# Forty-two of 65 weight blocks read in plain float32, with a ring of ten buffers

## The chip, the cores and the metric
The kernel runs on all 8 cores of one Trainium2 chip. Each core works alone on 2 of the 16 batch entries (128 rows of 512 numbers); nothing is exchanged. The metric is the device time of the slowest core, in microseconds (us). TensorE is called PE below (its weight loads PEld), VectorE DVE, ScalarE ACT, GpSimd POOL, and the engine that issues most transfers SP.

## The reference
The input is x of (16, 64, 512) and a context of the same shape, all float32. Four attention layers and four feed-forward layers follow in turn, each added to x after a layer norm of x:

```
x = x + L0_xattn(ln(x), ctx)     # one head of 512, rmsnorm of q, k and ctx, biases
x = x + L0_ffn(ln(x))            # base matrix, 28 experts of rank 8, top 2
x = x + L1_xattn(ln(x), ctx)     # 32 query heads, 8 key heads of 128, rotary, mask
x = x + L1_ffn(ln(x))            # 4-bit weights with scales, bias
x = x + L2_xattn(ln(x), ctx)     # 32 and 8 heads, rmsnorm of q and k, mask
x = x + L2_ffn(ln(x))            # 4 experts of rank 16, top 2
x = x + L3_xattn(ln(x), ctx)     # 32 and 4 heads, keys from ctx and x
x = x + L3_ffn(ln(x))            # base, bias, 8 experts mixed through cores
```

An attention layer is: q = x Wq, k = ctx Wk, v = ctx Wv, softmax(q k' scale + mask) v, times Wo.

## The kernel before
**Blocks.** Each large matrix is cut into blocks of 512 x 512 numbers (1 MB, laid out as 128 x 2048). There are 65 of them in the order `STREAM`: those of L0, k and v of L1, v of L2 around the F0 base, then for each of L1, L2, L3 eight query blocks and eight output blocks interleaved (`layer_blocks`: step i has q of group i and, from step 4, o of group i-4; twelve steps), with k of the next layer and the feed-forward bases F1 and F3 between. 64 come from memory; F1 is built on DVE from nibbles and scales.

**A block on PE.** `stream` multiplies a block in three parts. ACT copies the raw block to a rounded form, fp32r (`w_hi`, L377, two halves of 1024 columns). DVE and POOL subtract it from the raw block and so make the low part (`w_lo`; DVE L691, POOL L349; `low_shares` says who takes which columns). PE then runs 4 matmuls high by high (L1050), 4 high by low of the weights (L1037), and 4 low by high (L1043): 12 of 512 columns. The left sides, x, ctx and the attention outputs (`xT`, `cT`, `oT`), are cut into high and low too. Raw blocks have 5 buffers (`RAW`) and are loaded by SP when both subtractions of the block 5 before are done; the split forms have 4 (`SPLIT`).

**A group of heads.** One step of a layer handles four query heads. The query block gives 128 x 512 in a bank; DVE makes its rows (`rope` in L1, `norm_heads` in L2, `copy_rows` in L3), PE turns them (`turn_rows`, L1118), ACT copies them (`qT`). `scores`: in L1 and L2 PE computes them transposed, keys by queries (L1236), ACT copies them to `st_sb`, PE turns them back (L1279); in L3 they are computed straight, in 64-column tiles (L1228). DVE subtracts the maximum, ACT takes the exponent, DVE divides by the sum (`probs`, L935), PE turns probs (`turn_probs`, L1259), ACT copies (`pT`). `output` multiplies values by pT (L1249); in L1 and L2 the values of the two batch entries lie in 128 rows with zeros for the other entry. ACT and DVE make `oT` high and low (`high_o`, `low_o`), and the output block of the group is added in `sum_bank`. The parts lag each other: q turned one step later, scores two, probs turned three, output four.

**Between layers.** DVE adds the bank to x (`add_sum`), normalises (`layer_norm`), PE turns x (`turn_x`), ACT and DVE make the forms of x.

**Order.** All is written out by hand: each engine has one list of instructions and executes it in order, waiting on semaphores. There is no planner. SP issues the loads in order of use, the small tables and rows between the blocks (L291 to L328).

Of the kernel before, what the change touches and what calls it, by code (L numbers as in the profile page):

```python
# [23 lines left out]
P = 128  # L24
# [3 lines left out]
KC = D // P  # L28
# [32 lines left out]

def layer_blocks(lay):

    out = []
    for i in range(STEPS):
        if i < GROUPS:
            out.append((lay, "q", i))
        if lay == "L3" and i == 0:
            out += [("L3", "k", "x"), ("L3", "v", "x")]
        if 0 <= i - LAG_O:  # L70
            out.append((lay, "o", i - LAG_O))
# [4 lines left out]
STREAM = [("L0", "q"), ("L0", "k"), ("L1", "k", 0), ("L1", "k", 1), ("L1", "v", 0), ("L1", "v", 1)]  # L76
STREAM += [("L2", "v", 0), ("F0", "base"), ("L2", "v", 1)] + layer_blocks("L1")
# [11 lines left out]
RAW, SPLIT = 5, 4  # L89
AHEAD = 3  # L90
# [7 lines left out]
for f_, before_ in (("F0", ("L2", "v", 0)), ("F2", ("L3", "k", "ctx")), ("F3", ("L3", "q", GROUPS - 1))):  # L98
    DENSE.insert(DENSE.index(before_) + 1, (f_, "gate"))

SPLIT_PHASES = [0, 1, 2, 3, 4, 6, 7]
GATE_PHASES = [FFNS[f_].phase for f_ in GATES]

TURNS = [("x", 0), ("L0", "q"), ("L0", "k"), ("L1", "k", 0), ("L1", "k", 1), ("x", 1), ("x", 2)]
# [12 lines left out]
TRANSPOSED = GROUP_USES["L1"] + GROUP_USES["L2"]  # L117
OUTS = GROUP_USES["L1"] + GROUP_USES["L2"] + GROUP_USES["L3"]
SUMS = ["L0", "F0", "L1", "F1", "L2", "F2", "L3", "F3"]


def build(nc, a, out):
    with ExitStack() as ctx:
# [6 lines left out]
        bank = [ctx.enter_context(nc.psum_tensor(f"bank{i}", [P, 512], F32)) for i in range(8)]  # L130
        dense_bank, turn_bank, score_bank, pt_bank, o_bank, sum_bank = bank[0:2], bank[2], bank[3], bank[4], bank[5:7], bank[7]
# [5 lines left out]
        raw = [sb(f"w_raw{i}", BLOCK) for i in range(RAW)]  # L137
        split = [[sb(f"w_{p}{i}", BLOCK, F32R) for p in ("hi", "lo")] for i in range(SPLIT)]
# [5 lines left out]
        bq_row, bk_row, fn_row = sb("bq_row", D), sb("bk_row", D), sb("fn_row", D)  # L144
        m1, m2 = sb("m1", 4 * S), sb("m2", 4 * S)
        up = {"F0": sb("up_F0", 2 * D), "F2": sb("up_F2", D), "F3": sb("up_F3", D)}
# [3 lines left out]
        squares = rope_b  # L150

        kT = [sb(f"kT{i}", NKV) for i in range(2)]
        v = [sb(f"v{i}", BPC * NKV) for i in range(2)]
        qT = [sb(f"qT{i}", GH * P) for i in range(2)]
        s_sb = sb("s_sb", 512)
        st_sb = sb("st_sb", 2 * P)
        probs = [sb(f"probs{i}", 512) for i in range(2)]
        pT = [sb(f"pT{i}", 512) for i in range(2)]
        oT = [[sb(f"oT_{p}{i}", GH * P, F32R)[:, :].rearrange("p (h r) -> p h r", h=GH) for p in ("hi", "lo")] for i in range(2)]
# [17 lines left out]
        eps5, eps6 = small[:, 9:10], small[:, 10:11]  # L177
# [1240 lines left out]
```

## Time and profile before
| | |
|---|---|
| median of 3 runs | 395.91 us (395.71 to 397.19) |
| span of the profiled execution, slowest of 8 cores | 395.5 us; the other cores from 386.0 us |
| PE, PEld, DVE, ACT, POOL busy | 310.5, 227.6, 320.6, 213.9, 200.7 us |
| mean granted clock of PE on this core | 0.916 |
| read from memory | 72.16 MB, 183 GB/s over the span |

The profiled execution is the one that all rows come from: it is 395.5 us from its first instruction to its last, and the median of the runs is 0.4 us more. A busy share is an average over the span; a core's time is set by whichever wait ends last in each stage, so the stages are to be read one by one. Matmuls overlap in the rows (one starts before the one before has ended), so their pace is read from starts, not from durations.

### The profile page before, as it was taken

How to read it: one execution, taken by the hardware profiler on the slowest of the kernel's cores; microseconds unless marked ns; L12 is line 12 of the kernel's file. 1: busy time of each engine (PE TensorE's matmuls, PEld its weight loads, DVE VectorE, ACT ScalarE, POOL GpSimd, SP SyncE). 2: the span in 40 equal slices, each digit the busy share in tenths (PEclk: the TensorE clock that was granted, in tenths of full speed). 3: DMA queues.
4: the chain of work that ended last, by engine and by line, in shares of the span. 5: the costliest groups of instructions: out<-in, count | busy, mean ns of one | idle time of the engine just before them, and what ended most of it. 6: DMA issues, size and time to landing. Idle time of an engine off the chain costs nothing.

```text
span 395.5 us, 4301 instructions; the slowest of 8 cores (386.0 to 395.5 us)
## 1 busy us (share of the span) xinstructions
PE 310.5 (79%) x1400; PEld 227.6 (58%) x1400; DVE 320.6 (81%) x389; ACT 213.9 (54%) x353; POOL 200.7 (51%) x81
## 2 busy tenths in 40 slices
PE   2568876949957876978878696688699599995996
PEld 1447554626735644756555574466568478774774
DVE  2549789799999999957789999989549987999742
ACT  3564584726624644447577565654358456752722
POOL 4244254953656744553427355548029947555331
PEclk9996998979989898889999898989599989997999
DMA  7899999987253235254556262555534983560000
GB/s 175 236 264 297 306 321 270 320 296 254 106 190 133 104 126 194 109 167 165 207 205 210 110 239 94 236 227 181 197 108 161 290 293 114 209 212 2 0 0 27
DMA packets 12677, 72.69 MB, mean 184 GB/s; under 512 B 1792, under 2 KB 2688, under 8 KB 4464
## 3 DMA queue, kind: packets, MB, share of 16 engines
q1 hardware_dynamic: 12512, 72.36, 54.9%
q8 instruction: 11, 0.18, 0.2%
q14 instruction: 10, 0.08, 0.1%
q10 hardware_dynamic: 144, 0.07, 0.1%
HBM read 72.16 MB, written 0.26 MB: 183 GB/s over the span
## 4 chain that ended last, share of the span: by engine, by line
DVE 45%; PE 28%; issue 15%; DMA 6%; ACT 5%; SPq 1%; DVEq 0%; ACTq 0%
DVE w_lo L691 20%; PE bank L1037 6%; PE bank L1050 6%; PE bank L1043 6%; DMA small<-in_qkw 6%; DVE probs L935 2%; DVE small L917 2%; DVE s_sb L918 2%; DVE oT_lo L924 2%; DVE small L929 2%; PE bank L1118 2%; DVE rope_a L744 2%; PE bank L1249 2%; PE bank L1228 1%; DVE s_sb L913 1%
## 5 line engine op out<-in xcount | busy, mean ns | idle before, releaser
L349 POOL TENSOR_TENSOR w_lo<-w_raw,w_hi 128x1152 fp32r<-128x1152 f32 (+1 forms) x65 | 187.9, 2899 | 158.9 <-ACT w_hi L377 158.4
L691 DVE TENSOR_TENSOR w_lo<-w_raw,w_hi 128x896 fp32r<-128x896 f32 (+1 forms) x65 | 149.1, 2300 | 6.0 <-ACT w_hi L377 5.3
L377 ACT ACTIVATE w_hi<-w_raw 128x1024 fp32r<-128x1024 f32 x130 | 131.9, 1051 | 7.9 <-DMA w_raw<-in_w 7.9
L480 ACT ACTIVATE s_sb<-s_sb 128x256 f32<-128x256 f32 (+1 forms) x24 | 11.7, 488 | 63.9 <-DVE s_sb L918 63.9
L1050 PE MATMUL bank<-w_hi,xT_hi 128*128 128x512 f32 x120 | 41.5, 471 | 1.3 <-ACT xT_hi L424 1.0
L1043 PE MATMUL bank<-w_hi,xT_lo 128*128 128x512 f32 x120 | 39.0, 422 | 0.0
L1043 PE MATMUL bank<-w_hi,oT_lo 128*128 128x512 f32 x100 | 32.5, 451 | 7.2 <-DVE oT_lo L924 7.2
L1037 PE MATMUL bank<-w_lo,xT_hi 128*128 128x512 f32 x120 | 35.7, 422 | 1.2 <-DVE w_lo L691 1.1
L1037 PE MATMUL bank<-w_lo,oT_hi 128*128 128x512 f32 x100 | 30.7, 423 | 4.8 <-DVE w_lo L691 4.2
L1050 PE MATMUL bank<-w_hi,oT_hi 128*128 128x512 f32 x100 | 30.6, 429 | 4.2 <-ACT oT_hi L505 4.2
L1118 PE MATMUL bank<-identity,rows 128*128 128x128 f32 x128 | 21.5, 294 | 11.7 <-DVE rows L751 5.8
L1249 PE MATMUL bank<-pT,v 128*128 128x256 f32 x96 | 28.7, 427 | 2.1 <-ACT pT L491 2.1
L1037 PEld LDWEIGHTS bank<-w_lo,xT_hi 128*128 128x128 f32 x120 | 24.4, 206 | 8.4 <-DVE w_lo L691 3.2
L435 ACT ACTIVATE qT<-bank 128x512 f32<-128x512 f32 x25 | 14.9, 596 | 25.5 <-PE bank L1118 25.5
L1043 PEld LDWEIGHTS bank<-w_hi,xT_lo 128*128 128x128 f32 x120 | 22.7, 198 | 10.3 <-issue 6.2
L1050 PEld LDWEIGHTS bank<-w_hi,xT_hi 128*128 128x128 f32 x120 | 24.4, 215 | 7.1 <-issue 2.1
L1043 PEld LDWEIGHTS bank<-w_hi,oT_lo 128*128 128x128 f32 x100 | 19.8, 206 | 14.6 <-DVE oT_lo L924 8.2
L1118 PEld LDWEIGHTS bank<-identity,rows 128*128 128x128 f32 x128 | 16.2, 151 | 16.7 <-DVE rows L751 6.5
L1037 PEld LDWEIGHTS bank<-w_lo,oT_hi 128*128 128x128 f32 x100 | 19.2, 199 | 10.9 <-DVE w_lo L691 5.4
L393 ACT ACTIVATE small<-small 128x1 f32<-128x1 f32 (+1 forms) x21 | 6.2, 296 | 35.1 <-DVE small L709 26.5
L1249 PEld LDWEIGHTS bank<-pT,v 128*128 128x128 f32 x96 | 20.3, 215 | 7.4 <-ACT pT L491 3.5
L1050 PEld LDWEIGHTS bank<-w_hi,oT_hi 128*128 128x128 f32 x100 | 17.8, 198 | 8.7 <-issue 6.2
(133 smaller groups left out, 433.2 us busy)
## 6 DMA issues: line engine op xcount, KB each, us to landing
w_raw<-in_w SPq DMA_DIRECT2D x64, 1024.0 KB, 5.9
packed<-in_packed SPq DMA_DIRECT2D x1, 512.0 KB, 16.2
up_F<-in_upF SPq DMA_DIRECT2D x2, 256.0 KB, 8.3
gate_w<-in_gF SPq DMA_DIRECT2D x1, 504.0 KB, 20.0
up_F<-in_upF SPq DMA_DIRECT2D x1, 448.0 KB, 21.3
x<-in_x SPq DMA_DIRECT2D x1, 256.0 KB, 3.3
l_rows<-in_ctx SPq DMA_DIRECT2D x1, 256.0 KB, 3.5
fn_row<-in_fn SPq DMA_DIRECT2D x1, 256.0 KB, 10.9
```

The source lines that it names most:

```text
L349: nc.gpsimd.tensor_tensor(lo[:, share], raw[n % RAW][:, share], hi[:, share].bitcast(F32), ALU.subtract).then_inc(w_lo_pool, 1)
L377: nc.scalar.activation(split[n % SPLIT][0][:, half], raw[n % RAW][:, half], ACT.Copy).then_inc(w_hi, 1)
L435: nc.scalar.activation(dst, src, ACT.Copy, scale=scale).then_inc(turn_free, 1)
L480: nc.scalar.activation(sv, sv, ACT.Exp, scale=scale).then_inc(s_exp, 1)
L691: nc.vector.tensor_tensor(lo[:, share], raw[n % RAW][:, share], hi[:, share].bitcast(F32), ALU.subtract).then_inc(w_lo_dve, 1)
L744: nc.vector.tensor_tensor(heads(rope_a[:, :]), src, table(C_COS, HD), ALU.mult)
L917: chain(nc.vector.tensor_reduce(mx, src, AX_X, ALU.max))
L1037: yield nc.tensor.matmul(dst, lhs(c)[0], wlo[:, c, :], start=False, stop=last and not low and c == KC - 1)
L1043: yield nc.tensor.matmul(dst, lhs(c)[1], whi[:, c, :], start=False, stop=last and bool(low) and c == KC - 1)
L1050: nc.tensor.matmul(dst, lhs(c)[0], whi[:, c, :], start=first and c == 0, stop=False)
L1118: ins = nc.tensor.transpose(dst, part, ident)
L1249: ins_ = nc.tensor.matmul(o_bank[n % 2][:, b * 256:(b + 1) * 256], of_b, p_[:, b * 256:(b + 1) * 256] if wide else p_[:, 0:256], start=Tru ...
```

## The change
- `native(block)` names the blocks that are used as loaded: 42 of 65. Their matmuls are plain float32 (`stream_raw`), 4 a block, with x, ctx and oT in plain float32 on the left. Split are: L1 q 4 to 7, L2 k, q 4 to 7 and o 4 to 6, L3 k and v of ctx, q 4 to 7 and o 4 to 7 (23).
- Raw blocks lie in a ring of ten buffers; a low half is written over its raw block in place, high halves have four buffers of their own. SP reloads a buffer when the block ten before has been used by PE.
- GpSimd makes no low halves; DVE makes them whole (2048 columns). POOL keeps five rotary additions and two bias additions.
- Scores of L1 and L2 come straight from 64-column tiles as in L3 (here with 64 keys); the transposed form, its copy and the turning back go.
- p by v in L1 and L2 takes the 64 rows of each batch entry instead of 128 rows with zeros. The two batch halves of a group lie in two banks (`o_banks`), one pair for all groups.
- L0's rows (norm weights and biases) come in one load of 6 rows on ACT's queue and are spread over the partitions, or turned, by PE. L0's k norm and features are rearranged so that the feature scale is applied after the matmul.
- L2's v blocks move from before L1 to steps 1 and 2 of L2; small loads are issued later; the F1 scales and nibbles are made in steps 4 to 7.
- ACT's and DVE's lists in L2 and L3 are reordered; the output parts of the tail stand one matmul into the output block instead of three parts later (`ahead[1]` for `ahead[3]`).

```diff
+RING, HIGH = 10, 4
+PLAIN_QUERIES = 4
+SPLIT_OUTPUTS = {"L1": (), "L2": (4, 5, 6), "L3": (4, 5, 6, 7)}
+def native(block):
+    if block[1] == "q":
+        return block[0] == "L0" or block[2] < PLAIN_QUERIES
+    if block[1] == "o":
+        return block[2] not in SPLIT_OUTPUTS[block[0]]
+    return block[1] == "base" or block[2:] == ("x",) or block[0] in ("L0", "L1") or block[:2] == ("L2", "v")
...
-                if n >= RAW:
-                    sp.wait_ge(w_lo_dve, n - RAW + 1)
-                    sp.wait_ge(w_lo_pool, n - RAW + 1)
+                if n >= RING:
+                    sp.wait_ge(*used(n - RING))
...
+                dve.wait_ge(w_hi, 2 * m + 2)
+                nc.vector.tensor_tensor(low_area(n), ring[n % RING][:, :], high_area(n).bitcast(F32), ALU.subtract).then_inc(w_lo, 1)
...
+            def stream_raw(dst, n, lhs, first, last, between={}, ready=None):
+                w = by_chunk(ring[n % RING][:, :])
+                pe.wait_ge(*((f1_ready, 4) if n == F1_BLOCK else (loaded[n % RING], 16 * slot_loads(n))))
+                for c in range(KC):
+                    if ready:
+                        ready(c)
+                    ins = nc.tensor.matmul(dst, lhs(c), w[:, c, :], start=first and c == 0, stop=last and c == KC - 1)
+                    if c in between:
+                        between[c]()
...
-                            for b in range(BPC):
-                                rows_, at = (1 - b) * S, g * P + (1 - b) * S
-                                ins_ = nc.tensor.matmul(score_bank[rows_:rows_ + S, 2 * P:4 * P], kT[LAYERS.index(lay)][:, at:at + S],
-                                                       q[:, b * 256:(b + 1) * 256], start=True, stop=True)
-                            ins_.then_inc(st_full, 1)
+                            for j in range(4):
+                                b = 1 - j % 2
+                                at, of_q = g * P + (1 - b) * S, b * 256 + (j // 2) * P
+                                for h in range(2):
+                                    ins_ = nc.tensor.matmul(score_bank[h * S:(h + 1) * S, j * S:(j + 1) * S], q[:, of_q + h * S:of_q + (h + 1) * S],
+                                                           kT[LAYERS.index(lay)][:, at:at + S], start=True, stop=True)
+                            ins_.then_inc(s_full, 1)
...
-                        if n >= 2:
-                            pe.wait_ge(o_lo, n - 1)
+                        if n >= 1:
+                            last = OUTS[n - 1]
+                            pe.wait_ge(*((o_lo, nth(SPLIT_OUTS, last)) if last in SPLIT_OUTS else (o_copied, n)))
```

## Rows read from the trace of the kernel before

**Rows 1.** The page: busy time and share of the span, then DMA in 40 slices.

```profile
PE 310.5 (79%) x1400; PEld 227.6 (58%) x1400; DVE 320.6 (81%) x389; ACT 213.9 (54%) x353; POOL 200.7 (51%) x81
...
DMA  7899999987253235254556262555534983560000
GB/s 175 236 264 297 306 321 270 320 296 254 106 190 133 104 126 194 109 167 165 207 205 210 110 239 94 236 227 181 197 108 161 290 293 114 209 212 2 0 0 27
```

**Rows 2.** Busy time by stretch: stages, then two windows of the head.

```profile
core 6: us, PE busy (x) PEld busy (x) DVE busy (x) ACT busy (x) POOL busy (x), PEclk, DMA share, GB/s
0.00:67.00 67.00, 43.31 (x169) 31.01 (x169) 43.93 (x59) 36.26 (x63) 28.36 (x20) 0.94 0.93 267
67.00:169.00 102.00, 80.42 (x333) 57.54 (x332) 95.09 (x114) 51.93 (x79) 56.83 (x21) 0.89 0.53 184
169.00:184.00 15.00, 12.34 (x53) 9.75 (x54) 9.14 (x17) 10.05 (x21) 8.35 (x4) 0.89 0.51 182
184.00:275.00 91.00, 73.89 (x321) 51.26 (x319) 82.00 (x90) 55.72 (x98) 46.41 (x18) 0.94 0.52 188
275.00:289.00 14.00, 8.43 (x29) 6.21 (x27) 8.03 (x20) 4.27 (x10) 1.70 (x2) 0.63 0.44 153
289.00:383.00 94.00, 83.42 (x462) 65.92 (x461) 78.02 (x83) 53.12 (x74) 57.78 (x18) 0.95 0.43 146
383.00:395.50 12.50, 8.70 (x41) 5.87 (x39) 4.37 (x11) 2.57 (x10) 1.27 (x1) 0.95 0.06 21
...
20.00:30.00 10.00, 5.83 (x24) 3.83 (x22) 4.69 (x5) 6.38 (x12) 5.03 (x3) 0.95 0.95 271
30.00:40.00 10.00, 9.33 (x37) 7.76 (x38) 9.44 (x14) 4.57 (x6) 4.73 (x4) 0.71 0.99 294
```

**Rows 3.** The costliest groups: line, engine, operation, busy us, mean ns, idle before.

```profile
L349 POOL TENSOR_TENSOR w_lo<-w_raw,w_hi 128x1152 fp32r<-128x1152 f32 (+1 forms) x65 | 187.9, 2899 | 158.9 <-ACT w_hi L377 158.4
L691 DVE TENSOR_TENSOR w_lo<-w_raw,w_hi 128x896 fp32r<-128x896 f32 (+1 forms) x65 | 149.1, 2300 | 6.0 <-ACT w_hi L377 5.3
L377 ACT ACTIVATE w_hi<-w_raw 128x1024 fp32r<-128x1024 f32 x130 | 131.9, 1051 | 7.9 <-DMA w_raw<-in_w 7.9
```

**Rows 4.** The chain in order of time, late in L3: start us, us, what.

```profile
369.36 1.02 PE bank L1228 x16
...
371.52 0.44 PE bank L1259 x4
...
373.83 0.86 PE bank L1249 x4
...
382.95 2.75 PE bank L1172 x12
```

**Rows 5.** PE's timeline in L1: starts of two successive query blocks.

```profile
94.03 1.28 PE L1050 MATMUL bank<-w_hi,xT_hi 128*128 128x512 f32 x4
...
102.12 1.28 PE L1050 MATMUL bank<-w_hi,xT_hi 128*128 128x512 f32 x4
```

**Rows 6.** DVE's timeline: low halves of 1408 and 896 columns.

```profile
23.81 1.62 DVE L691 TENSOR_TENSOR w_lo<-w_raw,w_hi 128x1408 fp32r<-128x1408 f32 x1
...
341.58 3.55 DVE L691 TENSOR_TENSOR w_lo<-w_raw,w_hi 128x896 fp32r<-128x896 f32 x1
...
370.64 1.08 DVE L691 TENSOR_TENSOR w_lo<-w_raw,w_hi 128x896 fp32r<-128x896 f32 x1
```

**Rows 7.** Groups of PE and PEld by form, plain float32 operands.

```profile
L1165 PE MATMUL bank<-up_F,pT 112*128 112x512 f32 x4 | 2.0, 611 | 0.6 <-ACT pT L491 0.6
...
L1249 PEld LDWEIGHTS bank<-pT,v 128*128 128x128 f32 x96 | 20.3, 215 | 7.4 <-ACT pT L491 3.5
```

**Rows 8.** The chain in the head, and the first block of L1 in PE's timeline.

```profile
5.83 22.21 DMA small<-in_qkw
...
67.25 2.05 PE L1050 MATMUL bank<-w_hi,xT_hi 128*128 128x512 f32 x4
```

**Rows 9.** Waits of all engines: engine line <- releaser, us in total, times, longest.

```profile
ACT s_sb L480 <- DVE s_sb L918: 63.9, 19, 6.7
```

More of the change, by code:

```diff
@@ L69, in layer_blocks @@
             out += [("L3", "k", "x"), ("L3", "v", "x")]
+        if lay == "L2" and i in VALUE_STEPS:
+            out.append(("L2", "v", VALUE_STEPS.index(i)))
         if 0 <= i - LAG_O:
@@ L136, in build @@
         xT, cT = [[sb(f"{n}_{p}", KC * P, F32R)[:, :].rearrange("p (c r) -> p c r", c=KC) for p in ("hi", "lo")] for n in ("xT", "cT")]
-        raw = [sb(f"w_raw{i}", BLOCK) for i in range(RAW)]
-        split = [[sb(f"w_{p}{i}", BLOCK, F32R) for p in ("hi", "lo")] for i in range(SPLIT)]
+        ring, low = [], []
+        for i in range(RING):
+            with nc.sbuf_tensor(f"w_ring{i}", [P, BLOCK], F32) as loaded_block:
+                ring.append(loaded_block)
+            low.append(sb(f"w_low{i}", BLOCK, F32R))
+        high = [sb(f"w_high{i}", BLOCK, F32R) for i in range(HIGH)]
         l0_rows = sb("l0_rows", 2 * D)
@@ L212, in slot_loads @@
         def slot_loads(n):
-            return len([m for m in range(n + 1) if m % RAW == n % RAW and m != F1_BLOCK])
+            return len([m for m in range(n + 1) if m % RING == n % RING and m != F1_BLOCK])
         def at(*block_):
@@ L235, in build, with high_area, low_area, by_chunk @@
         HALVES = [slice(0, BLOCK // 2), slice(BLOCK // 2, BLOCK)]
[L237 to L245 removed]
+        def high_area(n):
+            return high[SPLITTED.index(STREAM[n]) % HIGH][:, :]
+        def low_area(n):
+            return low[n % RING][:, :]
+        def by_chunk(area):
+            return area.rearrange("p (c n) -> p c n", c=KC)
         def heads(ap):
@@ L421, in high_x @@
             def high_x(phase):
-                for j in range(2):
-                    src = x_turned(phase, j)
-                    nc.scalar.activation(by_half(xT[0], j), src, ACT.Copy).then_inc(x_hi, 1)
+                act.wait_ge(*plain_x_ready(phase, 1))
+                nc.scalar.activation(xT[0], turned(x32), ACT.Copy).then_inc(x_hi, 1)
             def plain_x(phase):
@@ L429, in plain_x @@
                     src = x_turned(phase, j)
-                    ins = nc.scalar.activation(by_half(turned(x32), j), src, ACT.Copy)
-                    ins.then_inc(turn_free if phase == F2.phase and j else x_plain, 1)
+                    dst = xT32 if phase == 0 else turned(x32)
+                    nc.scalar.activation(by_half(dst, j), src, ACT.Copy).then_inc(turn_free if j else x_plain, 1)
             def copy_turned(use, dst, src, scale=1.0):
@@ new lines, in _ @@
+            nc.vector.tensor_tensor(cT[1], cT32, cT[0].bitcast(F32), ALU.subtract).then_inc(ctx_lo, 1)
+            use = ("L0", "k")
+            k_rows = rows_of(use)
+            dve.wait_ge(bk_copied, 1)
+            dve.wait_ge(dense_full, nth(DENSE, use))
+            nc.vector.scalar_tensor_tensor(out=k_rows, in0=dense_bank[DENSE.index(use) % 2][:, :], scalar=feat_r, in1=bk_row,
+                                           op0=ALU.mult, op1=ALU.add).then_inc(k_biased, 1)
+            dve.wait_ge(k_biased, 1)
```

655 lines of the change are left out of this document (308 added, 347 removed).

## The prediction
> **What bounds the kernel now.** I read four views. The totals and slices [rows 1]: no engine is full (DVE 81%, PE 79%), and the DMA slices are at 9 only until about 65 us, then 2 to 6. The table by stages [rows 2] tells why: until 67 us the DMA engines are 93% busy at 267 GB/s, and in the L1 stage (67 to 169) DVE is busy 95.1 of 102 us, in L2 82.0 of 91. The chain of waits has `w_lo` on DVE as its longest line, and the costliest groups [rows 3] price it: 149.1 us on DVE, 187.9 on POOL and 131.9 on ACT go into cutting 65 weight blocks into a high and a low half. The two subtractions also hurt each other: one of 896 columns takes 1.08 us alone and 3.55 us while POOL runs its own [rows 6]. So there are three regimes: a head fed by DMA, L1 and L2 paced by DVE, and L3, the nearest to PE's pace, with 83.4 us PE busy in 94.
>
> **Blocks in plain float32.** A split block is 12 fp32r matmuls of 512 columns; twelve such follow each other in 2.75 us, 0.229 each. A plain float32 matmul is shown as two instructions, and four instructions of 256 columns take 0.86 us, so 0.43 for 512 columns [rows 4]. A plain block (4 matmuls, 8 instructions of 512) is 8 x 0.43 = 3.43 us. PE pays 0.68 us more for each of the 42 plain blocks of 65: +28.6 us of PE work. That is the price. What goes:
> - ACT: 130 halves of 1.05 us become 46, -88 us. The copies of x and ctx are about as many as before.
> - POOL: all 187.9 us.
> - DVE: 149.1 us become 23 whole subtractions of 2048 columns with POOL quiet. From 1.08 us at 896 and 1.62 at 1408 columns [rows 6] I get 2.3 each, 53 us; the bound above is POOL's presence (3.55 x 2048/896 = 8.1 us), which its idleness rules out. With 17 of 24 low outputs (0.7 us each, as every DVE pass over 512 columns) gone as well, DVE falls from 320.6 to about 212, less where ops of the groups ran beside POOL: 200 to 212.
>
> DVE is then no longer the slowest in any layer, PE is, and the cost of the blocks, hidden behind DVE today, is exposed. So I sum PE by stage.
>
> **Attention steps.** An L1 step that waits for little runs from 94.03 to 102.12 [rows 5]: 8.09 us, 5.50 of it two blocks, so 2.6 for the rest (queries turned, scores, scores turned back, probs turned, p by v). The change drops the turning back with an ACT copy behind it. It makes scores from 16 instructions of 64 columns; sixteen of 128 take 1.02 [rows 4], and half of that is 0.51. p by v in 64 rows may run as two halves side by side (0.43 instead of 0.86), or lose this in switching. Bounds for the rest: 1.5 to 2.8 (nothing won, something lost); I take 2.1, nearer the row than its half, as the sixteen of 128 take 1.02 us where the pace of 0.215 for 256 columns, two tiles side by side, makes 16 x 0.107 / 2 = 0.85 due: going over to small tiles costs something that doesn't shrink with them. A rule speaks against the small tiles: by the Trainium skill, TensorEngine Tiling (Array Packing), Instruction Overhead, each matmul has about 60 cycles of overhead and one should not tile a side that is already small. By it 64 columns would cost the same as now and no less, so the rest would be 2.3 and the sum 3 us more; the 1.02 against 0.85 leans its way.
>
> **Head, now 67 us.** Two blocks (L2 v) leave it, and six small loads and three broadcasts of bias rows leave the queue (the table `qkw` took 22.21 us to land and held the chain [rows 8]); the rows come at once on ACT's queue and PE spreads them. The first three slices of 9.9 us move 175, 236 and 264 GB/s [rows 1], so 6.7 MB have landed at 30 us, and the stretch from 30 to 40 moves 294 [rows 2]. F0's block is the 7.5th MB, so 32.5 us; L1 v1 the 9th, 37.7; the first query block the 10th, 41. PE needs 7 x 3.43 = 24 us for its blocks, less than DMA needs to bring them, so loads still pace the first 33 us. Then F0 (to 36.5), its experts (38.5), L1 v1 with the normalisation beside it, and x turned: L1 starts at about 46. -21 us, of which two blocks (6.9) reappear in L2.
>
> **L1.** 12 plain and 4 split: 41.2 + 11.0 + 8 x 2.1 (16.8) = 69. Idle I put at 8: the first blocks after a wait run slow (four matmuls 2.05 us at 67.25 [rows 8], about 2.0 when the clock is up for eight), and the last groups form a chain scores, exp, probs, p by v. DVE: of its 95.1 us here 19 low halves are 19 x 2.3 = 44; the other 51 (groups, ropes, F1's weight) stay, six whole low halves add 14: 65, below 77, so DVE hides; where that cover fails (steps 4 to 7, with F1's nibbles and scales in them) rival 3 begins. ACT has 52 and loses more than it gains. DMA: the fullest step takes 2.1 MB in 8.3 us, 253 GB/s, below the 294 shown and with ten buffers ahead. SP now waits for a block's last matmul before it reloads its buffer, and m1, m2, the F1 weight's inputs and `up` stand behind such waits; with ten blocks between load and use they come some 40 us before they are needed or soon after, and I cost that at nothing. 77 instead of 102: -25.
>
> **L1 to L2**: the same chain; F1 plain +0.7, x and its plain copy as before, low half of x off the path: 16 instead of 15, +1.
>
> **L2.** 11 plain (two moved here) and 7 split: 37.7 + 19.3 + 17.2 = 74, idle 8: 83 with rounding, instead of 91: -8. **L2 to L3** stays at 14.
>
> **L3.** 10 plain and 9 split with L3 v: 34.3 + 24.8 = 59; the rest of a step is scores 1.02, p by v 0.86, two times four transposes at 0.44 [rows 4] and 0.2 between them: 3.0, x 8 = 24. Together 83, idle 8: 91 instead of 94, -3. This is the stage where PE's price eats nearly all.
>
> **End**: F3's block plain, +0.7, a little waiting in it: 13.5 instead of 12.5, +1.
>
> Sum: 46 + 77 + 16 + 83 + 14 + 91 + 13.5 = 340.5. The profiled execution is 395.5 long and the median of the runs 395.9, 0.4 above. I add 1 for things left out (ten-buffer waits, three row matmuls of 0.86): **342 us**, 0.864 of before. Own range 333 to 352.
>
> **Rivals.**
> 1. The steps stay paced by hand-overs. One pair of banks now holds all outputs of a group (before: one bank a group, two in turn), so each output waits for the copy of the one before; DVE and ACT are in-order, and ACT's exponent in L2 and L3 stands behind two copies. Speaks for it: ACT's exponent waited 63.9 us in 19 waits for DVE's shift [rows 9], and POOL's absence doesn't shorten that. Against: a slack of a whole step lies between the parts. At 1 us in each of 24 steps less 4 hidden: +20, 362 us.
> 2. Fewer waits keep the clock up: 0.89 to 0.95 in the layers and 0.63 from 275 to 289 [rows 2]. At full clock, and 3 idle instead of 8 a layer: -15, 327 us.
> 3. The head gains (-21, as above) and the layers nothing but the few us of L2 v's cover, because F1's weight, the ropes and whole low halves fall into steps that PE makes short, so DVE sets L1 as before: 395.9 - 21 = 375 us.
> 4. Slower than before: the weight loads of plain float32 no longer hide, so its 512-column matmuls don't run one behind the other. The only ones of this width in the trace average 611 ns an instruction [rows 7], latency in it, in place of 427. If that were their pace, a plain block costs 8 x 0.18 = 1.5 us more, 42 of them 62, the time 404. It decides from 0.16 us an instruction on (54 us / 336). Against it: 256 columns keep 0.215 an instruction with a load of 215 ns [rows 7] beside each, and 512 columns have twice the time to hide it.
>
> A rule speaks for rival 4: by the Trainium skill, TensorE: Matmul & The Clock Gate, Weight-path perf modes, the fast weight load is off when the input is FP32. A load there is columns / 1.2 ns, 107 for 128; eight a block standing open would be an estimate of 36 us more, 378 in all. The trace speaks against an open load at 256 columns.
>
> **Chances.** Forecast (333 to 352) 0.55; rival 1 0.22; rival 2 0.13; rival 3 0.05; rival 4 0.04, and 0.01 that gains and losses cancel. Range for 8 in 10: 325 to 364. Within 0.5% (about what a measurement can tell from no change) 0.01, slower 0.04, faster 0.95.
>
> **What would show it.** Plain blocks 3.4 us from first to last matmul (else rival 4); the granted clock by stage above 0.93 (rival 2 if near 1); first plain block of L1 at 46 (head); an L1 step with q split and o plain in 8.3 us (near 9.5: rival 1); DVE busy near 205, low halves 2.3 us each; PE idle in the layers mostly behind `oT` copies and probs. The prediction is wrong if PE's busy share stays at 79% or if DMA slices stay at 9 beyond the head.

## The result and the profile after

The changed kernel runs in 323.9 us (median, 323.66 to 324.09) against 396.2 us for the kernel before on the same chip: ratio 0.8164, 95% interval 0.8128 to 0.82. The forecast was 342 us, and 323.9 lies outside its range of 325 to 364. It came out near rival 2 (327 us: PE idles 3 us a layer instead of 8, and its clock stays up).

In some executions the cores of one die are granted a lower clock; those are left out of every ratio, and kernels are compared only within one of the four series below, each on a chip of its own.

The page of the changed kernel: busy time and share of the span, then PE, the granted clock and DMA in 40 slices of 8 us (the answer to [rows 1]).

```profile
PE 304.3 (95%) x1398; PEld 176.0 (55%) x1398; DVE 188.8 (59%) x317; ACT 127.9 (40%) x251; POOL 9.5 (3%) x15
...
PE   2999989989999999999999999998999999999995
...
PEclk9999999999999999999999999999999999999999
DMA  7999999999999566877747775624999646000000
```

PE was 79% busy and is 95% busy; its own busy time hardly changed (310.5 to 304.3 us), as the price of the plain blocks is paid by the full clock. The DMA slices stay at 9 until 105 us instead of 79 (the prediction read 65 from the same row; six slices of 9.9 us show a 9, from 20 to 79 us). That the slices stay at 9 beyond the head was one of the prediction's signs of being wrong, and it came; but PE waits for no weight block.

Busy time by stage, changed kernel: the head, L1 with L2's first key block, L1 to L2, L2, L2 to L3, L3, the end.

```profile
core 1: us, PE busy (x) PEld busy (x) DVE busy (x) ACT busy (x) POOL busy (x), PEclk, DMA share, GB/s
0.00:51.30 51.30, 43.82 (x123) 21.58 (x124) 16.32 (x42) 14.43 (x40) 1.88 (x9) 1.00 0.96 299
51.30:127.40 76.10, 74.22 (x365) 39.86 (x365) 53.90 (x95) 27.29 (x48) 5.15 (x5) 1.00 0.87 285
127.40:140.00 12.60, 11.93 (x44) 7.02 (x45) 4.87 (x8) 5.23 (x15) 1.23 (x1) 1.00 0.87 305
140.00:217.80 77.80, 76.00 (x390) 43.89 (x389) 54.34 (x82) 41.27 (x81) 0.00 (x0) 1.00 0.62 218
217.80:223.00 5.20, 4.58 (x23) 3.31 (x24) 1.84 (x14) 1.17 (x5) 0.00 (x0) 1.00 0.17 33
223.00:309.00 86.00, 84.69 (x421) 55.07 (x420) 53.80 (x69) 36.48 (x57) 0.00 (x0) 1.00 0.47 158
309.00:321.90 12.90, 9.06 (x37) 5.29 (x35) 3.69 (x9) 2.01 (x8) 1.26 (x1) 1.00 0.06 21
```

The rows of before in [rows 2] are cut at slightly other points. Cut at the same instructions, the kernel before reads:

```profile
0.00:67.20 67.20, 43.42 (x169) 31.01 (x169) 44.11 (x60) 36.41 (x64) 28.36 (x20) 0.94 0.94 267
67.20:171.00 103.80, 80.33 (x333) 57.59 (x333) 96.16 (x115) 52.27 (x80) 56.87 (x22) 0.89 0.54 187
171.00:183.80 12.80, 12.13 (x53) 9.51 (x53) 7.69 (x14) 9.35 (x19) 8.11 (x4) 0.87 0.45 154
183.80:281.40 97.60, 75.48 (x326) 52.17 (x324) 87.30 (x95) 56.80 (x101) 48.14 (x18) 0.93 0.54 195
281.40:289.20 7.80, 7.24 (x23) 5.63 (x24) 2.93 (x14) 3.39 (x7) 0.36 (x1) 0.56 0.09 32
289.20:383.00 93.80, 83.22 (x462) 65.79 (x461) 78.02 (x83) 53.12 (x74) 57.58 (x18) 0.95 0.43 146
```

So the head gives 15.9 us, L1 27.7, L1 to L2 0.2, L2 19.8 (although it now holds two more blocks), L2 to L3 2.6, L3 7.8, and the end takes 0.4: 73.6, the whole difference of the spans (395.5 and 321.9). In the three layers DVE fell from 96, 87 and 78 us of work to 54 in each, and PE's idle time from 23.5, 22.1 and 10.6 us to 1.9, 1.8 and 1.3. So 51.2 of the 55.3 us that the layers gave are idle time of PE. Its busy time went from 80.3, 75.5 and 83.2 us to 74.2, 76.0 and 84.7: what the plain blocks add and what the higher clock gives back nearly cancel.

The costliest groups, changed kernel (the answer to [rows 3]):

```profile
L689 DVE TENSOR_TENSOR w_low<-w_ring,w_high 128x2048 fp32r<-128x2048 f32 x23 | 52.5, 2288 | 10.1 <-ACT w_high L390 10.0
L390 ACT ACTIVATE w_high<-w_ring 128x1024 fp32r<-128x1024 f32 x46 | 45.7, 1048 | 0.0
```

A low half takes 2.29 us with GpSimd quiet, as estimated from [rows 6]. What PE waited for (us in total, times, longest):

```profile
PE bank L1126 <- DMA identity<-in_ident: 5.7, 1, 5.7
PE o_banks L1261 <- ACT pT L495: 2.4, 3, 0.8
```

Behind the first instruction's 5.7 us, PE's longest wait is 0.8.

PE's timeline, changed kernel: the start, and one step of L1.

```profile
8.09 2.07 PE L1122 MATMUL o_banks<-bias_F,identity 6*128 6x512 f32 x2
9.95 3.62 PE L1122 MATMUL bank<-bias_F,identity 6*128 6x512 f32 x4
13.50 6.59 PE L1042 MATMUL bank<-w_ring,probs 128*128 128x512 f32 x8
19.92 3.60 PE L1042 MATMUL bank<-w_ring,oT 128*128 128x512 f32 x8
...
51.33 7.11 PE L1042 MATMUL bank<-w_ring,l_rows 128*128 128x512 f32 x16 [0.61 <-ACT l_rows L438]
...
84.06 3.60 PE L1042 MATMUL bank<-w_ring,oT 128*128 128x512 f32 x8
87.59 0.70 PE L1261 MATMUL o_banks<-pT,v 64*128 64x256 f32 x4
88.22 1.20 PE L1024 MATMUL bank<-w_high,xT_hi 128*128 128x512 f32 x4
...
89.58 0.69 PE L1246 MATMUL bank<-kT,qT 128*64 128x64 f32 x16
90.19 0.97 PE L1017 MATMUL bank<-w_high,xT_lo 128*128 128x512 f32 x3
...
92.58 2.74 PE L1042 MATMUL bank<-w_ring,oT 128*128 128x512 f32 x6
```

Read from starts, a plain block of eight instructions takes 3.44 us (19.92 to 23.36, where the next group starts), 3.47 at the start of L1 (51.33 to 58.27 for sixteen) and 3.53 in the step shown (84.06 to 87.59); the step, 84.06 to 92.58, takes 8.52. In the head the first query block takes 6.42 us (13.50 to 19.92), nearly twice as long, though the granted clock is shown as 1.00 there. That is the part of the head that the forecast missed.

### The profile page after: what moved, and what is told of

Its sections match the earlier page's. It is cut to its first block, busy times and chain, and to the rows that moved or that the text cites. A ratio compares the mean times of both kernels' runs of the same rounds, so it can differ in the third digit from the quotient of the medians.

```text
span 321.9 us, 3923 instructions; the slowest of 8 cores (320.3 to 321.9 us)
## 1 busy us (share of the span) xinstructions
PE 304.3 (95%) x1398; PEld 176.0 (55%) x1398; DVE 188.8 (59%) x317; ACT 127.9 (40%) x251; POOL 9.5 (3%) x15
## 4 chain that ended last, share of the span: by engine, by line
PE 85%; DVE 5%; ACT 4%; issue 3%; DMA 1%; DVEq 0%; ACTq 0%
PE bank L1042 42%; PE bank L1017 7%; PE bank L1024 7%; PE bank L1011 7%; PE o_banks L1261 5%; PE bank L1110 5%; PE bank L1236 3%; PE bank L1246 2%; PE bank L1271 2%; PE bank L1173 1%; DMA identity<-in_ident 1%; ACT w_high L390 1%; DVE w_low L689 1%; PE bank L1166 1%; PE bank L1094 1%
## 5 line engine op out<-in xcount | busy, mean ns | idle before, releaser
L1042 PE MATMUL bank<-w_ring,oT 128*128 128x512 f32 x144 | 66.5, 597 | 0.1
L1042 PE MATMUL bank<-w_ring,l_rows 128*128 128x512 f32 x136 | 63.1, 601 | 2.1 <-ACT l_rows L438 1.6
L689 DVE TENSOR_TENSOR w_low<-w_ring,w_high 128x2048 fp32r<-128x2048 f32 x23 | 52.5, 2288 | 10.1 <-ACT w_high L390 10.0
L390 ACT ACTIVATE w_high<-w_ring 128x1024 fp32r<-128x1024 f32 x46 | 45.7, 1048 | 0.0
L1042 PEld LDWEIGHTS bank<-w_ring,oT 128*128 128x128 f32 x144 | 25.6, 190 | 25.6 <-issue 24.4
L1042 PEld LDWEIGHTS bank<-w_ring,l_rows 128*128 128x128 f32 x136 | 24.1, 190 | 27.2 <-issue 24.8
L1042 PE MATMUL bank<-w_ring,cT 128*128 128x512 f32 x48 | 22.1, 592 | 0.0
L1261 PE MATMUL o_banks<-pT,v 64*128 64x256 f32 (+1 forms) x96 | 19.6, 413 | 2.4 <-ACT pT L495 2.4
L903 DVE TENSOR_REDUCE small<-s_sb 128x4 f32<-128x256 f32 (+1 forms) x24 | 12.2, 508 | 10.2 <-ACT s_sb L484 8.2
L503 ACT ACTIVATE oT<-o_banks 128x512 f32<-128x512 f32 x17 | 10.1, 592 | 14.6 <-PE o_banks L1261 14.6
L1017 PE MATMUL bank<-w_high,xT_lo 128*128 128x512 f32 x48 | 15.5, 414 | 0.0
L1024 PE MATMUL bank<-w_high,xT_hi 128*128 128x512 f32 x48 | 14.7, 427 | 0.0
## 6 DMA issues: line engine op xcount, KB each, us to landing
bias_F<-in_biasF SPq DMA_DIRECT2D x2, 256.0 KB, 21.6
```

The source lines that it names most:

```text
L390: nc.scalar.activation(high_area(n)[:, half], ring[n % RING][:, half], ACT.Copy).then_inc(w_hi, 1)
L689: nc.vector.tensor_tensor(low_area(n), ring[n % RING][:, :], high_area(n).bitcast(F32), ALU.subtract).then_inc(w_lo, 1)
L903: chain(nc.vector.tensor_reduce(sm, sv, AX_X, ALU.add))
L1017: yield nc.tensor.matmul(dst, lhs(c)[1], whi[:, c, :], start=False, stop=last and bool(low) and c == KC - 1)
L1024: nc.tensor.matmul(dst, lhs(c)[0], whi[:, c, :], start=first and c == 0, stop=False)
L1042: ins = nc.tensor.matmul(dst, lhs(c), w[:, c, :], start=first and c == 0, stop=last and c == KC - 1)
```

## The experiments

Four questions: was it DVE's work on the low halves that held the old kernel back; do the plain blocks cost PE 0.68 us each, as the sum had it; what made the head slow; and does the rest of the change (GpSimd idle, ten buffers) carry a part. Not tested alone are the new form of the scores, p by v in 64 rows, the pair of output banks and the new order of the lists.

### First series (before: 395.6 us)

**b_nolow** is the kernel before, every block still in 12 matmuls, with nearly all work on the low halves taken away.

```diff
-            return slice(0, cut), slice(cut, BLOCK)
+            return slice(cut - 64, cut), slice(cut, cut + 64)
```

> The kernel before with both low subtractions cut to 64 columns each (the other columns of the low half are zeros, written once by GpSimd at the start), so the low parts of the weights are left out of the result; all 65 blocks still take 12 matmuls. Theory A (the old time was PE waiting for DVE's low halves, and with the waits go the clock drops): about 330 us, granted clock above 0.97, PE work 268 us at full rate. If the plain blocks' price of 28.6 us on PE were felt fully and nothing else differed, this would beat the changed kernel after the head: the layers together 10 to 15 us shorter than its 252. Rival B (the gain came from plain blocks, scores and p by v, not from DVE): 370 us or more.

Measured: 316.9 to 318.5 us, ratio 0.8035 (0.7991 to 0.8079). The low halves on DVE and GpSimd are worth 78 us, more than the whole change, and 12 us more than the expectation gave them. Its page (of an execution of 323.1 us, whose slowest core spans 321.3):

```profile
PE 283.2 (88%) x1400; PEld 213.8 (67%) x1400; DVE 172.9 (54%) x389; ACT 213.6 (66%) x353; POOL 44.2 (14%) x85
```

ACT still makes all 130 high halves (213.6 us busy, as before), the scores are still turned back, raw buffers are still five: none of these alone held the kernel. PE, with 12 matmuls in every block, is busy for 283.2 us at a granted clock of 0.979, 21 us less than in the changed kernel. L1 begins at 62.2 us on this core and at 55.2 on core 2 (span 308.9), against 51.3 in the changed kernel: part of the head's gain is not DVE's, and how it divides among the two blocks moved and the loads moved was not tested. This kernel is no candidate, since its results lack the low parts; it shows what a free subtraction would give.

**a_outs_plain** reads the seven split output blocks of L2 and L3 in plain float32 too: PE +0.68 us each, DVE and ACT less.

```diff
-SPLIT_OUTPUTS = {"L1": (), "L2": (4, 5, 6), "L3": (4, 5, 6, 7)}
+SPLIT_OUTPUTS = {"L1": (), "L2": (), "L3": ()}
```

> The changed kernel with the last seven split output blocks (L2 o 4 to 6, L3 o 4 to 7) plain too; 16 blocks stay split. Theory A (PE is never idle in the layers and the plain block costs 0.68 us more): 7 x 0.68 = 4.8 us slower, about 328.5. Rival B (the tails are held by the chain of scores, exponent and probs, and the low halves lie in it): no change or up to 2 us faster.

**a_warm** lets PE multiply zeros while it waits for its first data.

```diff
+            pe.wait_ge(warm_ready, 1)
+            for _ in range(11):
+                nc.tensor.matmul(sum_bank[:, 0:256], warm[:, 0:P], warm[:, :], start=True, stop=True)
```

> The changed kernel with eleven plain float32 matmuls of 256 columns on zeros ahead of PE's first wait, about from 1 to 6 us. Theory A (the head is 5.3 us over my 46 because PE runs at half rate until 19.9 us: the six row-spreading instructions at 0.85 to 1.0 us and L0's q block at 6.6 us instead of 3.43): with PE busy earlier it reaches full rate earlier, L1's first block starts at 46 to 48 instead of 51.3, and the time is 3 to 5 us less (about 319.5). Rival B (those blocks are slow for another reason, such as their data or the chain behind them): same time, within 1 us.

**a_nokeep** drops the two stretches of filler matmuls (`keep_clock`) that both kernels have in their last phases.

> The changed kernel without the 7 and 12 filler matmuls before F2's experts and after L3. Theory A (it is the fillers and the steady work that hold the clock at 1.0): the granted clock falls for part of F2's and F3's stage, and the time is 1 to 4 us longer. Rival B (the clock holds without them as the gaps are short): same time within 1 us.

Measured: a_outs_plain 332.8 to 333.9, a_warm 328.6 to 330.7, a_nokeep 332.0 to 335.2. The granted clock was only 0.96 to 0.986 in a_warm and a_nokeep, and the series had no run of the changed kernel itself, so these three say nothing of an effect of a few us. The first two were repeated beside a control; a_nokeep was not, and what the fillers are worth stays open.

### Second series (before: 396.1 us)

**a_ctrl** is the changed kernel as it is.

> The changed kernel itself, nothing altered, on this chip beside the others. The runs of the first set had clocks of 0.96 to 0.99 where the changed kernel's own profile had 1.0. Theory A (that chip grants less to any kernel): this one too shows 0.96 to 0.99 and about 329 to 330 us. Rival B (each of the four edits cost clock or work): 323.7 us at clock 1.0.

**a_warm2** is a_warm again.

> The changed kernel with eleven matmuls on zeros ahead of PE's first wait, again, now beside the unaltered one. Theory A (half rate until 19.9 us is what the head pays over my 46): 3 to 5 us less than the unaltered kernel beside it. Rival B: within 1 us of it.

**a_more** splits two plain blocks more, v of L2, which PE would do 1.4 us faster; ACT and DVE make their halves in the last two steps of L1.

```diff
...
+SPLIT_AT.update({("L1", 10): ("L2", "v", 0), ("L1", 11): ("L2", "v", 1)})
...
-                        dense_ctx((lay, "v", VALUE_STEPS.index(i)))
+                        dense((lay, "v", VALUE_STEPS.index(i)), ctx_rows)
```

> The changed kernel with L2's two v blocks split too (25 split, 40 plain); they are cut in L1's last two steps, where ACT and DVE have room. Theory A (PE bound, plain costs 0.68 us more): 1.4 us less than the unaltered kernel beside it. Rival B (the steps are held by something else, or DVE's end of L1 is made later by the two subtractions): same or 1 to 3 us more.

**a_pool** gives GpSimd 1152-column subtractions on an area of its own during L1, L2 and L3. Nothing waits for them.

```diff
+                    pool.wait_ge(noise_step, spins[0])
+                    nc.gpsimd.tensor_tensor(noise[:, :], noise[:, :], noise[:, :], ALU.subtract).then_inc(noise_step, 1)
```

> The changed kernel with GpSimd busy again in L1, L2 and L3: after each query block one (L1) or two subtractions of 1152 columns on an area of its own, which nothing reads. Theory A (DVE's low halves become 3 to 5 us beside it, as 3.55 against 1.08 for 896 columns before, but PE is what ends last and only some of them are late): DVE busy up by 20 to 30 us, time up by 2 to 8. Rival B (DVE has no cover left, the quiet GpSimd is itself worth most of the gain): 15 us or more slower.

Measured: a_ctrl 323.4 to 327.4 (0.8202, 0.8165 to 0.824); a_warm2 322.9 to 324.1 (0.8167, 0.8139 to 0.8196), not told apart from the control; a_more 328.0 to 328.4 (0.8286, 0.8258 to 0.8313), 4 us slower; a_pool 333.2 to 337.1 (0.8464, 0.8412 to 0.8515), 10 us slower with PE's work unchanged, between the two theories' bounds. In a_pool DVE's busy time is 210.3 us instead of 188.7, the same low halves now 2613 ns each instead of 2288, for 91 us of GpSimd work that nobody needs:

```profile
L707 DVE TENSOR_TENSOR w_low<-w_ring,w_high 128x2048 fp32r<-128x2048 f32 x23 | 60.0, 2613 | 8.8 <-ACT w_high L408 8.7
```

So the quiet GpSimd is a part of the gain by itself.

a_more's loss stands in two timelines at the turn from L1 to L2, DVE's:

```profile
124.64 2.29 DVE L690 TENSOR_TENSOR w_low<-w_ring,w_high 128x2048 fp32r<-128x2048 f32 x1 [0.98 <-ACT w_high L391]
126.85 0.68 DVE L713 TENSOR_TENSOR x<-bank,x 128x512 f32<-128x512 f32 x1
```

and PE's:

```profile
129.72 0.72 PE L1111 MATMUL bank<-identity,xn 128*128 128x128 f32 x4 [2.83 <-issue]
130.77 5.37 PE L1043 MATMUL bank<-w_ring,l_rows 128*128 128x512 f32 x8 [0.33 <-ACT l_rows L439]
```

The second low half waits for its high half and delays the addition to x behind it. PE stands still for 2.83 us, and the block after that takes 5.37 us where it takes 3.67 without the stop: one late instruction on DVE costs PE twice, once as idle time and once as half rate behind it.

### Third series (before: 397.0 us)

**a_ctrl2**, the control again:

> The changed kernel itself again, to stand beside the next three on the same chip. By both theories 323.4 to 324.5 us if that chip grants it full clock, as the last one did; about 329 if it grants 0.96 to 0.99.

**a_outs_plain2**, as a_outs_plain:

> The changed kernel with the last seven split output blocks plain, now beside the unaltered one. Theory A (PE is never idle in the layers; a plain block costs 0.68 us more): 4.8 us slower than it. Rival B (the tails are held by the chain of scores, exponent and probs): within 1.5 us.

**a_warm_spread** starts PE with six matmuls over zeros, and spreads L0's rows with matmuls over 128 rows (122 of them zeros) instead of 6. A third thing comes with it: the rows' load has to wait for the zeros, and the identity's load is issued ahead of it.

```diff
+            act.dma_start(ident, a["ident"]).then_inc(s_ident, 16)
+            act.wait_ge(rows_zeroed, 1)
             act.dma_start(row_in, a["rows"]).then_inc(s_rows, 16)
-            act.dma_start(ident, a["ident"]).then_inc(s_ident, 16)
...
+            for _ in range(6):
+                nc.tensor.matmul(sum_bank[:, 0:256], warm[:, 0:P], warm[:, :], start=True, stop=True)
...
-                return nc.tensor.matmul(dst, ident[0:ROWS_IN, i:i + 1].to_broadcast([ROWS_IN, P]), row_in, start=True, stop=stop)
+                return nc.tensor.matmul(dst, ident[:, i:i + 1].to_broadcast([P, P]), row_all, start=True, stop=stop)
```

> The changed kernel with six (not eleven) matmuls on zeros before PE's first wait, so that they end before the identity has landed, and the three row-spreading matmuls taking all 128 rows (122 of them zeros) instead of 6. In the run before, PE ran at full rate after the eleven, but they ended 3.5 us late, and the granted clock was 0.50 from 15 to 17 us, behind the six-row matmuls. Theory A (PE's rate in the head is what its work there grants it): full rate from about 7 us on, L0's q block in 3.4 us, L1's first block at 45 to 47 us, 4 to 6 us less than the unaltered kernel. Rival B (the rows' form has nothing to do with it): the clock falls all the same, 1 to 3 us less.

**a_more2** is a_more with the second low half moved behind the addition to x and the first rows of L2:

> The changed kernel with L2's two v blocks split, the second one's low half made on DVE after the rows of L2's second k, not at the end of L1. In a_more that low half stood ahead of the addition to x, PE was idle 2.8 us there and its next block took 5.37 us instead of 3.67. Theory A (that one wait made 4.5 of its 4 us, the split itself is worth 2 x 0.68): 1.4 us less than the unaltered kernel. Rival B (further low halves are late in any place): same or slower.

Measured: a_ctrl2 328.3 us (0.8278, 0.8241 to 0.8314); a_outs_plain2 331.9 (0.8359, 0.8319 to 0.8399); a_warm_spread 322.1 to 322.6 (0.8128, 0.8082 to 0.8174); a_more2 328.6 and 332.3 (0.8329, 0.8271 to 0.8388).

a_outs_plain2: between the turn of x ahead of L2 and the one behind it, core 1 takes 83.65 us instead of 81.72, +1.93 for three blocks; in L3 89.46 instead of 86.83, +2.63 for four. With 0.68 a block that is 2.04 and 2.72; measured are 0.64 and 0.66 a block. The price of a plain block is PE's work and nothing else, once PE is the bound.

a_more2 cures what it was to cure, and there is no gain. The stop at the turn is gone, but a new one comes two blocks later. DVE's timeline (rows of the query block before) and PE's, both on core 1:

```profile
145.85 0.69 DVE L751 TENSOR_TENSOR rows<-bank,small 128x512 f32<-128x512 f32 x1 [0.60 <-ACT small L408]
```

```profile
146.65 1.12 PE L1044 MATMUL bank<-w_ring,l_rows 128*128 128x512 f32 x2 [1.82 <-DVEq L754]
...
155.01 1.13 PE L1044 MATMUL bank<-w_ring,l_rows 128*128 128x512 f32 x2 [0.67 <-DVEq L754]
```

The control starts the same instructions at 146.67 and 155.02, with waits of 0.49 and none. In the first two steps of L2 the pace is set by the chain norm, rows, bank free, in which DVE stands; PE's faster blocks turn into waiting. There a plain block costs no time.

a_warm_spread in PE's timeline, core 3:

```profile
8.95 1.88 PE L1128 MATMUL bank<-bias_F,identity 128*128 128x512 f32 x4
10.67 3.60 PE L1048 MATMUL bank<-w_ring,probs 128*128 128x512 f32 x8
14.10 3.60 PE L1048 MATMUL bank<-w_ring,oT 128*128 128x512 f32 x8
...
45.52 4.96 PE L1048 MATMUL bank<-w_ring,l_rows 128*128 128x512 f32 x11 [0.62 <-ACT l_rows L442]
```

On all eight cores the first query block takes 3.6 or 3.7 us; in the changed kernel and its controls it takes 5.1 to 6.6. The first block of L1 starts at 45.5 on this core (50.3 in the control). This kernel beats the changed one: in its series it is 6 us under it in time (322.3 against 328.3), and 5 us by the spans of cores 0 to 3 in the profiled executions (316.1 to 317.6 against 321.4 to 322.6). The third part of the edit is no rival for the 5 us: on core 1 PE's first transposition starts later than in the control (6.09 against 5.02 us), and L1 still starts earlier (45.7 against 50.1). On core 6 of the control that transposition starts only at 8.72, which may be the sixth us. Some cores give a little back: on core 1 the granted clock is 0.89 from 15 to 20 us and 0.92 from 20 to 30, and L1 starts 39.6 us behind PE's first transposition, where core 3 has 38.9.

### Fourth series (before: 397.2 us)

There are no ratios here; what is read are single cores whose granted clock is near 1.00, and stages.

**a_ctrl3**, the control:

> The changed kernel with nothing altered, the control for the three kernels beside it on this chip. Both theories: between 323 and 331 us, as the same program gave 323.4 to 324.7 and 327.0 to 330.4 in the two series before; the others are read against this one.

**a_warm3** has the six warm-up matmuls and leaves the rows in 6:

> The changed kernel with six matmuls of 256 columns over zeros ahead of PE's first wait, and the six row-spreading matmuls left in their 6 rows (the kernel that won 4 to 5 us had the six matmuls and spread its rows over 128 rows of the array). Theory: what held PE at half rate into the first query block is the stretch of 5.5 us in which it works through 6 rows only; then the warm-up alone gives only what a fully rated start of that stretch saves, and the rate falls behind it, as it did with eleven warm-up matmuls (granted clock 0.50 to 0.81 between 13.3 and 18.6 us): first block of L1 1 to 2 us before the control's, time 1 to 2 us under it. Rival: the warm-up did it all and the 128 rows are not needed: first block 4 us before the control's, time 4 to 5 us under it.

**a_dve** puts DVE's load back:

```diff
+                for _ in range(2 * blocks):
+                    dve.wait_ge(noise_step, noises[0] + 1)
+                    nc.vector.tensor_tensor(noise[:, :], noise[:, :], noise[:, :], ALU.subtract).then_inc(noise_step, 1)
```

> The changed kernel with a dummy low half for each plain block of the steps of L1, L2 and L3: two subtractions of 1024 columns on DVE, on an area of its own, at the end of the step's DVE list (12 blocks in L1, 11 in L2, 10 in L3, 2.3 us each, 75.9 us in all; results unchanged). PE's work is the same, GpSimd's too. Theory A (DVE's load set the old pace, and its absence is what brought the gain): DVE in L1 goes from 53.9 to 81.5 us of work for 76 us of PE work, and each subtraction stands ahead of an operation that PE waits for; L1 takes at least 88 us instead of 76, L2 83 or more, L3 90 or more: time 20 to 45 us over the control, and the gaps lower PE's granted clock. Rival B (PE's own work sets the pace and DVE, at 59% of the span, has room for as much again as long as GpSimd is quiet): within 8 us of the control.

**a_ring7** has seven buffers for ten:

```diff
-RING, HIGH = 10, 4
+RING, HIGH = 7, 4
```

> The changed kernel with seven raw buffers instead of ten. Theory: the ring's depth matters only where the loads must run ahead. From 13 us to 130 us PE takes a block each 3.4 to 5 us and the loads bring one in 3.4 (1.05 MB at 299 to 310 GB/s), so the lead that the ring can hold, 7 blocks, is not used up: PE in L1 waits for no load, time within 2 us of the control. Rival: the head and L1 live on the lead of ten blocks (the loads run at 96% and 87% of the time there) and with seven the loads start later and PE waits for them: L1's stage 5 us longer or more, time 5 to 12 us over the control.

a_ctrl3: cores 0 to 3 at a clock of 1.00 and 319.4 to 321.8 us; cores 4 to 7 at 0.91 and 342.1 to 344.1.

a_warm3: cores 2 to 7 (clock 0.99 and more) end at 316.0 to 319.7 us, 3 us less. On cores 4 and 7 the first query block takes 3.7 us and L1 starts at 45.4; on cores 2, 3, 5 and 6 it takes 5.1 to 6.7, and L1 starts at 46.7 to 49.2. Core 2 shows the lower clock, behind the 6-row matmuls that end at 10.1:

```profile
10.00:13.00 3.00, 3.00 (x6) 1.35 (x6) 0.72 (x2) 0.24 (x1) 0.00 (x0) 0.73 0.95 271
13.00:15.00 2.00, 2.00 (x4) 0.79 (x3) 0.00 (x0) 0.00 (x0) 0.00 (x0) 0.56 1.10 355
```

So it is both: the warm-up brings the full rate forward, and the six-row stretch takes it away again on four of these six cores, as it did on all eight in a_warm2. On no core of a_warm_spread did the first two blocks slow.

a_dve holds 24 dummy low halves, not the 33 that the expectation counts: its line isn't reached in the later steps of L2 and L3, so 12, 6 and 6 a layer, 58.7 us in all. It took 380.5 to 386.8 us, some 60 us over the control's cores near 1.00, where the expectation had 20 to 45. L1 on core 4, where the clock stayed near full:

```profile
49.70:140.60 90.90, 77.82 (x365) 41.55 (x365) 82.24 (x119) 27.07 (x48) 5.18 (x5) 0.96 0.75 250
```

and on core 0 of the control:

```profile
48.80:124.90 76.10, 74.20 (x364) 39.83 (x365) 53.94 (x95) 27.28 (x48) 5.10 (x5) 1.00 0.88 291
```

L1 takes 90.9 us instead of 76.1 for 28.3 us more on DVE: 11.2 us of it are idle time of PE, 3.6 its slower pace. Theory A had said 88 or more, and its DVE work of 81.5 is 82.2. One of the waits, DVE's timeline and PE's:

```profile
69.69 2.48 DVE L700 TENSOR_TENSOR noise<-noise 128x1024 f32<-128x1024 f32 x2
72.09 2.28 DVE L691 TENSOR_TENSOR w_low<-w_ring,w_high 128x2048 fp32r<-128x2048 f32 x1
```

```profile
74.85 1.12 PE L1260 MATMUL bank<-kT,qT 128*64 128x64 f32 x16 [4.16 <-DVE s_sb L900]
```

The rest of its loss lies at a lower granted clock (on core 4 0.85 from 155 to 250 us and 0.83 behind it). How much of that comes from the gaps and how much from this chip isn't settled: in the control's cores 4 to 7 the clock was low too. In its other three executions the cores with a clock of 0.95 to 0.98 span 363 to 372 us, 42 to 51 over the control's 321. So 58.7 us of work on DVE alone give back most of the old time.

a_ring7: L1 takes the same on core 0 (76.1 us, both kernels), and then the theory fails. L2 takes 89.0 us instead of 81.7 and L3 98.0 instead of 85.9, at clocks of 0.98 and 0.97. Where L3 stops, in the waits of ACT:

```profile
ACT w_high L390 <- DMA w_ring<-in_w: 30.8, 7, 7.7
```

ACT's timeline:

```profile
263.57 2.00 ACT L390 ACTIVATE w_high<-w_ring 128x1024 fp32r<-128x1024 f32 x2 [6.48 <-DMA w_ring<-in_w]
...
265.96 0.59 ACT L495 ACTIVATE pT<-bank 128x512 f32<-128x512 f32 x1
```

PE's timeline:

```profile
266.60 2.08 PE L1261 MATMUL o_banks<-pT,v 128*128 128x256 f32 x4 [6.95 <-ACT pT L495]
```

The control has no such row: its ACT waits for no weight block. PE has no wait for a block in a_ring7 either; ACT is the one that is short of blocks. The high half is cut some steps ahead of its use, so it needs its block early; with seven buffers it has not been reloaded, and the copy that PE waits for is queued behind the cut. Neither theory had that: the rival expected the loss in the head and in L1.

## Why the prediction was wrong where it was

Between equal cuts (the forecast's own stages of L1 and L2 met at other points, so each is taken with the transition behind it):

| stage | forecast | measured |
|---|---|---|
| head, to L1's first block | 46 | 51.3 |
| L1 and L1 to L2 | 77 + 16 = 93 | 88.7 |
| L2 and L2 to L3 | 83 + 14 = 97 | 83.0 |
| L3 | 91 | 86.0 |
| end | 13.5 | 12.9 |
| sum | 340.5 | 321.9 |

**The step that failed: idle time and clock of the layers.** The forecast removed DVE as the bound and then kept 8 us of idle time a layer (where PE stands still), and took over the transitions from rows in which PE ran at a granted 0.89 and 0.63 [rows 2]. With DVE out of the way they are 1.9, 1.8 and 1.3 us, and the clock is 1.00. In L2 with its transition the forecast holds 8 + 5.6 us of idle time (14 less 8.43 busy) against 2.4 measured, 11.2 us too much; and the transition's instructions, busy for 7.24 us at 0.56, take 4.58 at 1.00, another 2.7. Together that is the 14 us by which the row is off. In L1 with its transition the idle time is 10.7 against 2.6, in L3 8 against 1.3: 26 us in all. The rows of L1 and L3 are off by less than their idle time because PE's work was sized too low there. L1's sum counts 16 blocks, and its stretch holds 17 (L2's first key block, 2.75 us, is the one left out); a step is 0.24 us longer than forecast, 1.9 us in eight of them, as shown below; L3's work was 83 and is 84.7. Rival 2 was just this and had 0.13. The argument that should have raised it stood in the prediction: DVE at 65 us in a stage of 77 leaves no one to wait for. The idle time had been DVE's: b_nolow takes away the low halves alone, DVE's and GpSimd's, and gets 78 us; a_dve puts work back on DVE alone, with GpSimd quiet, and L1 goes from 76 to 91. The two do not say how the 78 us divide between DVE's own work and GpSimd's slowing of it; a_pool's 10 us are for half of GpSimd's old work.

**Head: missed by 5.3 us, for a reason not in the forecast.** It had the loads pace PE until 33 us. They did not: from 5.7 us on PE was busy for all but 1.8 us, at half rate until 19.9. Six row-spreading matmul instructions take 5.4 us (8.09 to 13.50), where a_warm_spread needs 2.6 (7.34 to 9.92 on core 6), and the first query block 6.4 instead of 3.4: 5.8 us together. The forecast counted the spreading as "three row matmuls of 0.86" and no slow start. At full rate from the start L1 begins at 45.5 (a_warm_spread), close to the forecast's 46; that is luck, since the forecast came to 46 through loads that pace nothing.

**Right: the price of a plain block.** 3.43 forecast, 3.44 to 3.53 measured, rival 4 gone; seven blocks more in a_outs_plain2 cost 4.6 us in the trace and 3.6 by medians, for 4.8 forecast. On this the Trainium skill, TensorE: Matmul & The Clock Gate, Weight-path perf modes, says that the fast weight load is off for FP32 input. By the estimate made from it the time would have been 378. The trace shows no such price at 512 columns: the loads stand beside the matmuls, as eight instructions still follow each other at 0.43 us.

**DVE's fall: the low halves right, the rest too high.** 2.3 us a low half forecast, 2.29 measured; 200 to 212 us in all forecast, 188.8 measured. The part outside the low halves was sized at some 159 us and is 136. Most of that is the same operations running faster without GpSimd beside them: the sixteen 128x256 divisions that make `probs` take 8.1 us instead of 14.4, the sixteen subtractions of the maximum ahead of them 6.8 instead of 12.2, F1's two nibble steps 1.4 instead of 6.2. a_pool shows it the other way round: with GpSimd at work DVE takes 14 us more outside the low halves (21.6 less the 7.5 in them).

**Small miss: the step.** 8.3 us forecast, 8.52 measured. The forecast took 2.75 us for a split block from the twelve filler matmuls of `keep_clock` (L1172), and 0.86 for p by v, both durations in the chain [rows 4]; read from starts, the old step of [rows 5] divides otherwise. Its output block and p by v, kernel before:

```profile
98.56 1.17 PE L1050 MATMUL bank<-w_hi,oT_hi 128*128 128x512 f32 x4
...
101.44 1.02 PE L1249 MATMUL bank<-pT,v 128*128 128x256 f32 x4
```

The output block took 2.88 us (98.56 to 101.44), the query block, without the scores inside it, 3.16, and the rest 2.05: scores 0.58, turned back 0.22, p by v 0.68 (101.44 to 102.12), the two other turns 0.57. In the new step the plain output block takes 3.53, the split query block 3.10 and the rest 1.89: scores 0.61, p by v 0.63, the turns 0.65. So the rest is a little under the 2.1 taken, and it is the blocks that are 0.45 over (3.43 + 2.75 taken). What the change won in the rest is the turning back; the new scores cost as much as the old ones, which were four instructions of 256 columns, and p by v hardly less. The prediction weighed a rule here, from the Trainium skill, TensorEngine Tiling (Array Packing), Instruction Overhead: do not take a tiling factor from a dimension that is already small. The trace bears it out in part. The sixteen scores of 64 columns gain nothing on the form that they replace; but they take 0.61 us where sixteen of 128 columns take 1.02 [rows 4], so between tiles the narrower ones do pay, by less than half.

**A term at nothing: the waits for a free buffer.** The forecast costed SP's new waits at nothing "with ten blocks between load and use". Ten are enough, and a_ring7 shows that seven are not: about 7 us in L2 and 12 in L3, by a route (ACT's cut) that the forecast didn't name.

## What to carry to other kernels

When a change takes away the work of the engine that sets the pace, the idle time that it caused on the others goes too: take the new stage from the next engine's work, and don't carry over the old gaps or rows read at a lower clock. Reckon the depth of a ring of buffers for the first engine that reads a block, here ACT with its high half, and not for PE. Keep PE at work on operands of 128 rows from its first microsecond, and put nothing on DVE between a layer's last matmul and its turn of x.

## What the runs showed of the hardware

- The half rate at the start is not shown by the granted clock: 1.00 in the row of 0 to 51.3 us, while a block takes 6.4 us in it and 3.4 later. Only the pace of starts tells. After warm-up matmuls the row does show it (0.50 to 0.81 between 13.3 and 18.6 us in a_warm2), behind matmuls that use 6 of 128 rows.
- In a_more the block behind a stop of 2.8 us took 5.2 us instead of 3.5.
- GpSimd's subtractions on memory that nobody shares slow DVE's: a low half from 2288 to 2613 ns on average, the subtraction of the maximum (128x256) from 424 to 736 ns, 21.6 us in all for 91 us of GpSimd work (a_pool). DVE operations that read a bank kept their time: `rope_a` 686 ns each and the addition to x 692, with and without.
- A lower granted clock can come without a gap in PE's work: 0.81 from 80 to 110 us with PE busy 30.0 of 30 us (a_ctrl3, core 4).
